# Second layer's attention on whole float32 operands instead of split pairs, in an eight-core macaron transformer kernel

## The edit

In the second layer's attention the operands are no longer split. Weights are loaded by DMA directly into an area of 16 pieces of float32 that lies over both halves of the ring, without staging, rounding or subtraction; TensorE waits on the DMA itself. Normed tokens, q and k, v, probabilities and context are single float32 copies (hT32, QK32, V32, PT32, C32), laid over the memory of the split ones. Each product is one float32 matmul per pair of operands instead of three fp32r passes. ScalarE still copies q, k and v; the copies of the transposed probabilities and of the context are VectorE's alone. The first layer, the gla and the experts stay split. In the diff, "..." marks lines left out.

```diff
@@ -68,6 +68,7 @@
...
 RING, STAGING, LANDINGS = 8, 4608, 10
+WHOLE = 2 * RING
 ROLLED = (6, 7, 8)
...
@@ -144,15 +142,15 @@
...
-PARTS = ("start", 0), ("att", 0), ("moe", 0), ("att", 1), ("moe", 1)
+PARTS = ("start", 0), ("att", 0), ("moe", 0), ("moe", 1)
 SCHEDULE = weight_schedule()
...
 POOL_ROUNDS = (set(SCHEDULE["start", 0, 0] + SCHEDULE["start", 0, 2])
-               | {p for p in ORDER if p[:2] == ("moe", 0) and p[2] in FIRST_GROUPS}
-               | {p for w in SCHEDULE if w[:2] == ("att", 1) for p in SCHEDULE[w] if p[2] in ("wv", "wo")})
+               | {p for p in ORDER if p[:2] == ("moe", 0) and p[2] in FIRST_GROUPS})
 POSITION = {piece: n for n, piece in enumerate(ORDER)}
+FIRST_LAST = min(n for n, piece in enumerate(ORDER) if piece[:2] == ("moe", 1))
 ROLL_ORDER = [(g, part) for g in ROLLED for part in range(3)]
...
@@ -199,11 +197,20 @@
...
         raw = sb("raw", STAGING)
-        ring_h, ring_l = sb("ring_h", RING * PIECE, F32R), sb("ring_l", RING * PIECE, F32R)
+
+        with nc.sbuf_tensor("ring", [P, 2 * RING * PIECE], F32R) as ring:
+            ring_h, ring_l = ring[:, 0:RING * PIECE], ring[:, RING * PIECE:2 * RING * PIECE]
+        whole = sb("whole", WHOLE * PIECE)
         kept_h = sb("kept_h", KEPT_COLS, F32R)
         kept_l = sb("kept_l", KEPT_COLS, F32R)
-        _, QKh, QKl = hl("QK", 2 * 512)
-        Vh, Vl = sb("Vh", 2 * 512, F32R), sb("Vl", 2 * 512, F32R)
+
+        with nc.sbuf_tensor("QK", [P, 2 * 1024], F32R) as QK:
+            QKh, QKl = QK[:, 0:1024], QK[:, 1024:2048]
+        hT32, QK32 = sb("hT32", DC * S), sb("QK32", 3 * 512)
+
+        with nc.sbuf_tensor("V", [P, 2 * 1024], F32R) as V:
+            Vh, Vl = V[:, 0:1024], V[:, 1024:2048]
+        V32, PT32, C32 = sb("V32", 2 * 512), sb("PT32", 2 * S), sb("C32", 2 * S)
         PT_both, PTh, PTl = hl("PT", 2 * 384)
...
@@ -351,32 +362,35 @@
...
+        def lows_made(k, t):
+
+            return DC * (sum(other[0] != 3 for other in NORMS[:NORM_AT[k, t]]) + 1)
+
         def v_made_both(L, p):
...
             return sum((piece in POOL_ROUNDS) == by_pool for piece in ORDER[:n])
+
+        def wait_for_use(eng, L, r):
+
+            kind, n = ATT_ORDER[r]
+            if kind == "qk":
+                eng.wait_ge(qk_done, H * L + n + 1)
+            elif kind == "wv":
+                eng.wait_ge(v_done, v_made_both(L, n))
+            else:
+                eng.wait_ge(wo_done, H * L + 2 * n + 2)
...
             elif piece[0] == "att":
-                r = ATT_PIECES * piece[1] + ATT_ORDER.index(piece[2:])
-                if r < RING:
-                    return
-                if r < ATT_PIECES + RING and piece[1]:
-                    eng.wait_ge(down_done, piece_units(0, ROLLED[-1]) + 1)
-                    return
-                L, old = divmod(r - RING, ATT_PIECES)
-                kind, n = ATT_ORDER[old]
-                if kind == "qk":
-                    eng.wait_ge(qk_done, H * L + n + 1)
-                elif kind == "wv":
-                    eng.wait_ge(v_done, v_made_both(L, n))
-                else:
-                    eng.wait_ge(wo_done, H * L + 2 * n + 2)
+                r = ATT_ORDER.index(piece[2:])
+                if r >= RING:
+                    wait_for_use(eng, 0, r - RING)
             elif piece[2] in ROLLED:
...
@@ -424,6 +438,12 @@
...
                     sp.dma_start(sums_raw, sums_in).then_inc(ld_sums, 16)
+                if n == FIRST_LAST:
+                    sp.wait_ge(down_done, piece_units(0, ROLLED[-1]) + 1)
+                    for r in range(ATT_PIECES):
+                        if r >= WHOLE:
+                            wait_for_use(sp, 1, r - WHOLE)
+                        sp.dma_start(whole_place(r), att_in[r]).then_inc(ld_whole[r % WHOLE], 16)
                 after(sp, weight_ready, FREED_BY[n] + 1)
...
@@ -473,18 +493,14 @@
...
                 split(n)
-            past_at = POSITION[SCHEDULE["moe", 0, PAST_ENDS + 4][0]]
-            for n in range(START, past_at):
+            for n in range(START, FIRST_LAST):
                 if n == SUMS_ROUNDED_AT:
...
             gla_k_low()
-            next_at = POSITION[SCHEDULE[min(w for w in SCHEDULE if w[:2] == ("att", 1))][0]]
-            for n in range(past_at, next_at):
-                split(n)
             past_norm()
-            for n in range(next_at, len(ORDER)):
+            for n in range(FIRST_LAST, len(ORDER)):
                 split(n)
...
@@ -496,7 +512,7 @@
...
                 for c in range(DC):
-                    nc.scalar.activation(hT_view(hTh, c, t), zT_bank(k, t)[:, P * c:P * c + P], ACT.Copy,
+                    nc.scalar.activation(hT_view(hT32 if k == 3 else hTh, c, t), zT_bank(k, t)[:, P * c:P * c + P], ACT.Copy,
                                          scale=1.0 if w is None else lnw[:, w + c:w + c + 1])\
...
@@ -516,7 +532,7 @@
...
                 a = 512 * (p % 2) + 256 * t
-                nc.scalar.activation(Vh[:, a:a + 256], v_bank, ACT.Copy).then_inc(v_hi, 1)
+                nc.scalar.activation((V32 if L else Vh)[:, a:a + 256], v_bank, ACT.Copy).then_inc(v_hi, 1)
...
@@ -524,8 +540,8 @@
...
                     act.wait_ge(qk_done, g + 1)
-                    nc.scalar.activation(QKh[:, 512 * (g % 2):512 * (g % 2) + qkn], qk_bank(g)[:, 0:qkn],
-                                         ACT.Copy).then_inc(qk_hi, 1)
+                    made = QK32[:, qkn * (g % 2):] if L else QKh[:, 512 * (g % 2):]
+                    nc.scalar.activation(made[:, 0:qkn], qk_bank(g)[:, 0:qkn], ACT.Copy).then_inc(qk_hi, 1)
...
@@ -561,17 +577,18 @@
...
                 for j in range(1, H + 1):
-                    probsT_high(j - 1)
+                    if L == 0:
+                        probsT_high(j - 1)
                     if 2 <= j < H:
...
                         qk_high(j + 1)
-                    if j >= 2:
+                    if j >= 2 and L == 0:
                         context_high(j - 1)
...
                         v_high(L, (j + 1) // 2, (j + 1) % 2)
-                    if j == 1:
+                    if j == 1 and L == 0:
                         context_high(0)
...
@@ -741,19 +758,10 @@
...
                     g = H * L + j
-                    a = 512 * (g % 2)
+                    o = slice(512 * (g % 2), 512 * (g % 2) + qkn)
                     dve.wait_ge(qk_hi, g + 1)
-                    def less(o, n):
-                        return v.tensor_tensor(QKl[:, a + o:a + o + n], qk_bank(g)[:, o:o + n],
-                                               QKh[:, a + o:a + o + n].bitcast(F32), ALU.subtract)
-                    if L == 0:
-                        less(0, qkn).then_inc(qk_ready, 1)
-                    else:
-                        q_rest = wrote(less(0, P))
-                        less(P, S)
-                        dve.wait_ge(dve_step, q_rest)
-                        v.tensor_tensor(QKl[:, a:a + P], qk_bank(g)[:, qkn:qkn + P],
-                                        QKl[:, a:a + P].bitcast(F32), ALU.add).then_inc(qk_ready, 1)
+                    v.tensor_tensor(QKl[:, o], qk_bank(g)[:, 0:qkn], QKh[:, o].bitcast(F32), ALU.subtract)\
+                        .then_inc(qk_ready, 1)
...
@@ -785,7 +793,11 @@
...
                     g = H * L + j
-                    a, n = 384 * (g % 2), (qn + P if L == 0 else S)
+                    if L == 1:
+                        dve.wait_ge(probsT_done, g + 1)
+                        v.tensor_copy(PT32[:, S * (g % 2):S * (g % 2) + S], turned[:, 0:S]).then_inc(pt_ready, 1)
+                        return
+                    a, n = 384 * (g % 2), qn + P
                     dve.wait_ge(pt_hi, g + 1)
...
@@ -793,6 +805,10 @@
...
                     a = S * (g % 2)
+                    if L == 1:
+                        dve.wait_ge(ctx_done, g + 1)
+                        v.tensor_copy(C32[:, P * (g % 2):P * (g % 2) + P], ctx_bank[:, 0:P]).then_inc(ctx_ready, 1)
+                        return
                     dve.wait_ge(ctx_hi, g + 1)
...
@@ -801,14 +817,14 @@
...
                     v_low(L, 0, 0)
-                qk_low(0)
-                qk_low(1)
-                if L == 0:
+                    qk_low(0)
+                    qk_low(1)
                     dve.wait_ge(ld_mask, 16)
...
                 normalise(0)
-                v_low(L, 0, 1)
+                if L == 0:
+                    v_low(L, 0, 1)
                 normalise(1)
...
@@ -816,11 +832,11 @@
...
                         normalise(j)
-                    if j + 1 < H:
+                    if j + 1 < H and L == 0:
                         qk_low(j + 1)
...
                         context_low(j - 1)
-                    if j + 1 < H and (L, j) != EARLY_V:
+                    if j + 1 < H and L == 0:
                         v_low(L, (j + 1) // 2, (j + 1) % 2)
...
@@ -1059,15 +1075,11 @@
...
                     gla_quotient(1, gla_reciprocal(1, 1))
-                    hT_low(3, 0)
                     gla_output_low(1)
...
```

(81 more changed lines are left out.)

## The computation

```python
def ffn(x):                       # called twice, on layernorm(x)
    h = rmsnorm(x, ln1_w)
    q, k, v = (h @ wq), (h @ wk), (h @ wv)        # (2, 256, 16, 128) heads
    scores = einsum('bqhd,bkhd->bhqk', q, k) / sqrt(128)
    attn = softmax(where(causal, scores, -1e9))
    ao = einsum('bhqk,bkhd->bqhd', attn, v).reshape(b, s, H * HD) @ wo
    x = x + ao
    ...                           # rmsnorm, 16 experts top 6, shared expert
x = x + 0.5 * ffn(layernorm(x))
x = x + gla(layernorm(x))
x = x + 0.5 * ffn(layernorm(x))
```

## Baseline

| what | before |
|---|---|
| timed runs, median (lowest to highest) | 265.38 us (265.02 to 267.12) |
| the profiled execution, span of the slowest core | 263.6 us (cores 263.1 to 263.6) |
| mean granted TensorE clock | 0.999 to 1.000 on all cores |
| busy, whole span | PE 253.2, PEld 231.2, DVE 198.2, ACT 157.3, POOL 170.8 us |
| 172.5 to 186 us (layer 2's attention, first heads) | PE 12.74, DVE 11.37, ACT 7.77, POOL 4.82 us of 13.5 |
| 186 to 226 us (its steady part) | PE 39.49 (x327), DVE 34.88 (x133), ACT 27.55 (x81), POOL 33.85 (x33) us of 40 |
| 226 to 230 us (its end) | PE 3.82, DVE 1.74, ACT 0.66 us of 4 |
| 230 to 263.6 us (experts of layer 2) | PE 30.79, DVE 20.37, ACT 16.51, POOL 16.47 us of 33.6 |
| chain of waits that ended last | PE 63%, DVE 24%, ACT 7% of the span |

### Its profile

One profiled execution on the slowest core, in us unless ns is written; L12 is line 12 of the kernel. 1 busy time (PEld: TensorE's weight loads), 2 busy tenths in 40 slices (PEclk: granted clock), 3 DMA queues, 4 the chain that ended last, 5 costly groups with the idle time before them and its releaser, 6 DMA issues.

```text
span 263.6 us, 5579 instructions; the slowest of 8 cores (263.1 to 263.6 us)
## 1 busy us (share of the span) xinstructions
PE 253.2 (96%) x1852; PEld 231.2 (88%) x1852; DVE 198.2 (75%) x704; ACT 157.3 (60%) x404; POOL 170.8 (65%) x142
## 2 busy tenths in 40 slices
PE   8999999999998989999999998899999999999995
PEld 2689999999996779999999974488999999599994
DVE  4678887888876799455578978769888888488553
ACT  2579687878773576666547623246777776365551
POOL 2739899999945279998326815022999996067550
PEclk9999999999999999999999999999999999999999
DMA  6956668876356046788623740001655445214000
GB/s 141 304 168 145 154 156 229 208 170 183 99 144 145 34 122 167 203 200 187 172 73 80 135 108 2 0 0 42 122 126 194 119 123 159 83 62 117 2 0 20
DMA packets 15723, 32.29 MB, mean 122 GB/s; under 512 B 1744, under 2 KB 2384, under 8 KB 15696
## 3 DMA queue, kind: packets, MB, share of 16 engines
q1 hardware_dynamic: 15552, 31.74, 47.8%
q10 hardware_dynamic: 144, 0.20, 0.2%
HBM read 31.80 MB, written 0.13 MB: 121 GB/s over the span
## 4 chain that ended last, share of the span: by engine, by line
PE 63%; DVE 24%; ACT 7%; issue 3%; POOL 2%; DVEq 0%; ACTq 0%
PE bank L1086 40%; PE bank L1126 5%; PE bank L1233 5%; ACT bank L536 4%; PE bank L1189 4%; PE bank L1296 3%; DVE QK L747 3%; DVE work L782 3%; DVE bank L765 2%; PE bank L1200 2%; DVE Vl L736 2%; DVE Cl L800 2%; PE bank L1103 2%; DVE work L865 2%; DVE Cl L797 1%
## 5 line engine op out<-in xcount | busy, mean ns | idle before, releaser
L455 POOL TENSOR_TENSOR ring_l<-raw,ring_h 128x512 fp32r<-128x512 f32 (+1 forms) x82 | 115.2, 1418 | 52.6 <-ACT ring_h L510 50.8
L510 ACT ACTIVATE ring_h<-raw 128x512 fp32r<-128x512 f32 (+1 forms) x67 | 45.2, 692 | 4.5 <-DMA raw<-att_dram 4.5
L1086 PE MATMUL bank<-ring_h,hT 128*128 128x256 f32 (+1 forms) x200 | 36.1, 301 | 0.0
L536 ACT ACTIVATE bank<-bank,nmax 128x256 f32<-128x256 f32 (+1 forms) x48 | 19.7, 410 | 25.8 <-DVE nmax L765 25.8
L858 DVE SCALAR_TENSOR_TENSOR work<-work,bank 128x192 f32<-128x192 f32 (+2 forms) x54 | 15.7, 333 | 20.3 <-ACT work L591 20.2
L1086 PEld LDWEIGHTS bank<-ring_h,hT 128*128 128x128 f32 x200 | 30.2, 189 | 0.2 <-DVE hT L728 0.2
L455 POOL TENSOR_TENSOR kept_l<-raw,kept_h 128x768 fp32r<-128x768 f32 (+3 forms) x18 | 29.7, 1661 | 0.8
L1086 PE MATMUL bank<-kept_h,hT 128*128 128x384 f32 (+3 forms) x144 | 28.2, 317 | 0.0
L1086 PE MATMUL bank<-hT,ring_h 128*128 128x256 f32 x192 | 28.1, 282 | 0.0
L1126 PE MATMUL bank<-zeros 128*128 128x512 bf16 x90 | 25.8, 420 | 1.2 <-DVE zeros L991 1.2
L1189 PE MATMUL bank<-QK 128*128 128x128 f32 (+1 forms) x144 | 24.9, 298 | 0.2 <-DVE QK L755 0.2
(11 more groups left out here) (161 smaller groups left out, 614.2 us busy)
## 6 DMA issues: line engine op xcount, KB each, us to landing
raw<-att_dram SPq DMA_DIRECT2D x68, 256.0 KB, 4.1
raw<-gu_dram SPq DMA_DIRECT2D x18, 384.0 KB, 4.0
raw<-dn_dram SPq DMA_DIRECT2D x10, 384.0 KB, 3.7
raw<-gu_dram SPq DMA_DIRECT2D x4, 256.0 KB, 3.6
raw<-dn_dram SPq DMA_DIRECT2D x2, 256.0 KB, 3.9
raw<-gu_dram SPq DMA_DIRECT2D x1, 368.0 KB, 4.3
raw<-gu_dram SPq DMA_DIRECT2D x1, 352.0 KB, 6.8
front<-front_dram ACTq DMA_DIRECT2D x1, 194.0 KB, 3.2
```

The costliest lines, as they stand in the source:

```text
L455: nc.gpsimd.tensor_tensor(lo, raw_place(n), hi.bitcast(F32), ALU.subtract)\
L510: nc.scalar.activation(place(piece)[0], raw_place(n), ACT.Copy).then_inc(act_rounded, 1)
L536: last = nc.scalar.activation(score_bank(g)[:, a:b], score_bank(g)[:, a:b], ACT.Exp, bias=nmax[:, q:q + 1], scale=-1.0, accum_out=rsum[:, ...
L1086: last = nc.tensor.matmul(o, a, b, start=start and n == 0, stop=stop and n == len(hi + lo) - 1, skip_group_check=not (start and stop))
```

## Timing with the edit

Change in run time: +1.1%.

The changed kernel takes 268.5 us (median; 268.41 to 269.35), the kernel before beside it 265.23 us (265.02 to 267.12). The ratio of their runs is 1.0111, 95% interval 1.0078 to 1.0143; the two medians alone give 1.0123. It is slower by about 3 us: little, but its fastest run lies above the slowest of the kernel before. Some executions of these kernels are 20 us and more longer, with the cores of one die at a lower granted clock, so all times compared here are of the other executions.

What follows compares the result with a forecast made beforehand. TensorE and VectorE were both taken as near their limit in layer 2's attention, with float32 products adding TensorE work. 265.4 + 7.5 (price) - 2.3 (given back) = 270.6 us, range 267 to 276.5.

Steps and rivals of the forecast that it cites:

- both TensorE and VectorE are near their limit: Layer 2's attention, steady part: TensorE busy 39.49 and VectorE 34.88 of 40 us, so relieving copy engines gives little.
- four passes for three: Layer 2's attention: a float32 matmul assumed to take four passes, the split product three; 3.6 to 4.0 us a head against 3.30.
- The price: TensorE's added time for float32 products over 15 heads of layer 2's attention: 4.5 to 10 us, 7.5 in the sum.
- The give-back: Low parts gone at both ends of layer 2's attention chain: 2 to 3 us saved, 2.3 in the sum.
- The two transposes: Probability transposes in each head of layer 2's attention, put at 0.14 us of TensorE time.
- The other side, three passes' price: Layer 2's attention: float32 costs only three passes, TensorE stays at 3.2 us a head: 262 us; faster by over 1% 0.06.
- Off the path: Layer 2's attention: removed DMA staging and GpSimd's splitting (33.85 us busy in the steady part) lie off the path.
- The part behind the attention: The experts behind layer 2's attention were forecast to keep their time, 33.6 us.

## Afterwards

### Why the prediction was right

**The main cause.** A float32 product of 256 columns costs TensorE 0.43 us, as much as four passes at the rate of a bf16 matmul, where the split product's three fp32r passes cost 0.36 us, and TensorE had no idle time in the steady part of the second attention to hide it in. With three fp32r passes in place of each float32 product, loads and copies as in the changed kernel and the weights read from resident ones, the time was 262.33 us instead of 268.5 (ratio to the kernel before 0.9875, interval 0.9851 to 0.9899), and a head went from 3.70 to 3.30 us. The change is the sum of two parts, seen on core 3 between the last transpose ahead of the attention and the first behind it: +6.1 us for the products, -3.1 us for the rest of the change, above all the low parts that are gone, +2.95 in all.

**The step: both TensorE and VectorE are near their limit, so relief of VectorE gives little if TensorE gets more to do. Right.** Before the change the chain of waits ran over VectorE in every head of the steady part, and VectorE was busy 34.88 of 40 us. Its own loop took 3.30 us a head, as long as TensorE's. With VectorE's splitting taken away and TensorE's passes kept the same, the step stayed at 3.30 us. With that work put back as idle subtractions, the changed kernel took 268.69 us against 268.5. Where two loops are equally long, shortening one gives nothing, and lengthening the other is paid in full.

**The step: four passes for three. Right in size, and the price at the lower end.** The forecast took 0.42 to 0.47 ns per column and pass, the bf16 and the fp32r rate, and 3.6 to 4.0 us per head. Measured: 0.43 us / (4 x 256) = 0.42 ns and 3.70 us. The dearer fp32r rate does not carry over: an fp32r pass of 256 columns takes 0.12 us, a bf16 matmul of 512 took 0.216. The forecast charged every column alike; the context, whose passes in the split form were partly 128 columns wide, cost 0.44 us as float32 and 0.46 as fp32r, so only the products of 256 columns became dearer. The trace has two records per float32 matmul and does not show the four passes one by one. The Trainium skill, page "FP8 and Floating Point Precision", section "TensorE Precision Notes", says that true FP32 makes four passes through the array, high and low parts by each other. The trace agrees: at a granted clock of 1.00, 0.43 us at 2.4 GHz is 1,032 cycles for 256 columns, 4.03 a column.

**The terms that were mis-sized.** The price was put at 4.5 to 10 us, in the sum at 7.5 (15 heads at 0.3 to 0.7 us make 4.5 to 10.5); it was 6.1 (4.87 in the twelve steady steps, 1.06 ahead of them, 0.15 behind), because the middle of the two rates was taken. The give-back was put at 2 to 3 us, in the sum at 2.3; it was 3.1, just above that range. Ahead of head 2 it is 1.95 us: TensorE began q and k 2.19 us after the last transpose of the normed tokens in the kernel before and 1.36 us in the changed one, and no longer waits for low parts ahead of the first scores. At the end it is 0.70. The part that was not foreseen is 0.48 us in the steady part. Nearly all of it is two heads, which took 3.71 and 3.40 us instead of 3.30 in the kernel before. VectorE also has one operation more there, of 0.59 us (it writes Y), and, with a loop as long as TensorE's, had no slack for it. With three passes and no splitting the first of these heads took 3.34 us, the second 3.30. Timeline of the kernel before, core 3, where that head's mask, at 187.77, follows late and TensorE waits for the probabilities' low part:

```profile
186.82 0.41 DVE L736 TENSOR_TENSOR Vl<-bank,Vh 128x256 fp32r<-128x256 f32 x1
187.15 0.59 DVE L714 TENSOR_SCALAR Y<-front,mv,scales 128x256 f32<-128x256 f32 x1
187.77 0.43 DVE L765 CUSTOM_DVE_ANT_0 bank<-bank,mask 128x256 f32<-128x256 f32 x1
188.59 0.50 PE L1103 MATMUL bank<-PT,Vh 128*128 128x256 f32 x2 [0.20 <-DVE PT L790]
```

So both terms missed, by 1.4 and 0.8 us and in the same direction for the total, and the forecast of 270.6 us (267 to 276.5) came out 2.1 us high. The two transposes, read as 0.14 us from one start, take 0.21 us in the changed kernel. In the split form transposes and three-pass scores take 0.58 us together, 0.22 more than the 0.36 of three passes, so it seems that the start of the first pass of the scores is drawn early there. With 0.21 the lower bound for a head would have been 3.66 us instead of 3.6.

**The other side, three passes' price: 262 us.** That was the time named for the case in which float32 cost no more than three fp32r passes. The run made so took 262.33 us. The condition did not hold, but the size of what hung on it was read well; a head was put at 3.2 us there and took 3.30.

**Off the path, as forecast.** GpSimd's splitting (33.85 us busy in the steady part) and the staging of 32 pieces are gone, and with three fp32r passes for each product the steady step stayed at 3.30 us. The part behind the attention kept its time: 33.94 us before, 33.97 after, on core 3.

### What to carry to other kernels

Before operands are unsplit to spare the copy engines, count the price on TensorE: here a float32 product of 256 columns took 0.43 us, and one of three fp32r passes was 17% cheaper at 0.36. Where the split form needed passes of 128 columns (0.46 against 0.44 us for the context) it was not cheaper. Relief of an engine counts only where the matrix engine waits for it, here at both ends of the attention (2.65 of the 3.1 us) and in two heads of the steady part (nearly all of the other 0.48). Measure or bound the two parts apart before choosing: here +6.1 and -3.1 us lie behind a change of 3.

### What the runs showed of the hardware that was not expected

With a single fp32r pass for each product of the second attention the kernel took 252.49 us (one execution), and the granted TensorE clock fell in stretches, which the profiled executions of the other kernels here do not show in this attention. Busy times of that kernel on core 3 by head (length, PE, PEld, DVE, ACT, POOL, granted clock, DMA share, GB/s):

```profile
175.61:178.58 2.97, 2.96 (x15) 2.67 (x15) 1.91 (x7) 0.95 (x3) 0.00 (x0) 0.50 0.44 157
...
189.30:191.75 2.45, 1.84 (x13) 1.44 (x13) 1.61 (x7) 1.32 (x5) 0.00 (x0) 1.00 0.82 254
191.75:194.20 2.45, 1.85 (x12) 1.45 (x12) 1.61 (x7) 1.33 (x5) 0.00 (x0) 1.00 0.24 53
194.20:196.66 2.46, 2.05 (x12) 1.61 (x12) 1.62 (x7) 1.18 (x5) 0.00 (x0) 0.87 0.25 93
196.66:199.66 3.00, 2.99 (x13) 2.70 (x13) 1.76 (x7) 1.21 (x4) 0.00 (x0) 0.50 0.96 294
199.66:202.60 2.94, 2.93 (x14) 2.64 (x14) 1.61 (x6) 1.33 (x4) 0.00 (x0) 0.50 1.01 401
202.60:205.14 2.54, 1.93 (x14) 1.53 (x13) 1.48 (x6) 1.62 (x5) 0.00 (x0) 0.95 0.54 214
```

TensorE had been busy 1.85 of 2.45 us per head; then the clock went to 0.50, the 1.2 GHz level, for two heads of 3.00 and 2.94 us, and came back. An earlier fall covers two heads from 175.61 us. Such heads take 0.5 us more, and the 252.49 us of that run include it. That the idle time caused the fall is inferred, as no run isolates it. The loads do not go with it: their DMA share was 0.82 in a head at full clock, 0.44 in one at half, and 0.25 where the clock fell.
